# A graph and mixture-of-experts kernel: accumulated expert rows, batched slot tables, and a middle stage with normal rows on ScalarE

## The edit

Four things change. `route` compares 14 columns at a time in bf16 on VectorE, with tile number and lane of a row in separate products; GpSimd has no part in it. The weight of a row is stored behind its normal row (16 columns more) and comes with the gather, so `experts` multiplies by it. In the first MoE the scatter adds into the residual table in DRAM, a group's scatter waits for the one before it, and the filling with zeros is gone; the normal rows are stored twice, once for each choice. The middle stage, now `project_and_split`, loads the finished sum, ScalarE writes the normal rows two tiles ahead of the turning, six PSUM buffers hold the products, the residual is added from PSUM in one operation a tile, and VectorE writes the third piece itself.

```diff
@@ project_nodes, sync @@
-                keep.copies(sp)
-            if zeroed:
-                sp.wait_ge(zm, 1)
-                filled = zero_fill(sp, zeroed, zf, zs)
+                keep.early(sp)
...
-                    sp.dma_start(xn_rows.rearrange("(i p) d -> p i d", p=P)[:, at, :], xn_all[:, at, :]).then_inc(xs, 16)
+                    for rows in xn_rows:
+                        sp.dma_start(rows.rearrange("(i p) d -> p i d", p=P)[:, at, :], xn_all[:, at, :]).then_inc(xs, 16)
@@ combine_and_split, now project_and_split @@
+    HOLD = 6
...
-        po = k.ps(ctx, "mid_products_ps", [P, 2, 512])
+        po = k.ps(ctx, "mid_products_ps", [P, HOLD, 512])
...
             def load(g):
-                if g >= 2:
-                    sp.wait_ge(xa, 2 * (g - 1))
-                for n in range(2):
-                    own = rows[n * S.ROWS:(n + 1) * S.ROWS, :].rearrange("(i p) d -> p i d", p=P)
-                    sp.dma_start(y[:, g % 2, n, :, :], own[:, at(g), :]).then_inc(gt[g], 16)
+                own = rows[g * GROUP * P:(g + 1) * GROUP * P, :].rearrange("(i p) d -> p i d", p=P)
+                sp.dma_start(x_res[:, at(g), :], own).then_inc(xl[g], 16)
@@ scalar @@
-            def weigh(g):
-                act.wait_ge(gt[g], 32)
-                for n in range(2):
-                    for t in tiles(g):
-                        v = y[:, g % 2, n, t % GROUP, :]
-                        last = nc.scalar.activation(v, v, ACT.Copy, scale=weight[:, n, t:t + 1])
-                    last.then_inc(wd, 1)
...
+            def normal(t):
+                j = t % GROUP
+                if t >= GROUP:
+                    act.wait_ge(tp, t + 1 - GROUP)
+                nc.scalar.activation(xn[:, j, :], x_res[:, t, :], ACT.Identity, bias=nm[:, j:j + 1],
+                                     scale=rs[:, j:j + 1]).then_inc(nn, 1)
+
             def products(g):
+                act.wait_ge(rc, 2 * (g + 1))
+                for t in range(g * GROUP, g * GROUP + 2):
+                    normal(t)
                 turned(g * GROUP)
                 for t in tiles(g):
+                    if t + 2 < (g + 1) * GROUP:
+                        normal(t + 2)
                     if (t + 1) % GROUP:
                         turned(t + 1)
                     act.wait_ge(pj, t + 1)
...
             for s in range(NG + 1):
                 if s < NG:
-                    root(s)
-                if s >= 1:
-                    piece(s - 1, 0)
+                    products(s)
                 if s + 1 < NG:
-                    weigh(s + 1)
+                    root(s + 1)
                 if s >= 1:
                     piece(s - 1, 1)
                 if s < NG:
-                    products(s)
-                if s >= 1:
-                    piece(s - 1, 2)
+                    piece(s, 0)
@@ vector @@
-            def add(g):
...
-            def normal(g):
+            def scales(g):
                 dve.wait_ge(rt, g + 1)
                 dve.reciprocal(rs[:, :], sd[:, :]).then_inc(rc, 1)
-                dve.wait_ge(rc, g + 1)
+                dve.wait_ge(rc, 2 * g + 1)
+                dve.scalar_tensor_tensor(out=nm[:, :], in0=mv[:, :, 0], scalar=-1.0, in1=rs[:, :],
+                                         op0=ALU.mult, op1=ALU.mult).then_inc(rc, 1)
+
+            def residual(g):
+                steps = GROUP + 1
                 for t in tiles(g):
...
+                    dve.wait_ge(ev, t + 1)
+                    dve.wait_ge(nn, t + 1)
+                    dve.scalar_tensor_tensor(out=x_res[:, t, :], in0=product(t), scalar=both[:, t:t + 1],
+                                             in1=x_res[:, t, :], op0=ALU.mult, op1=ALU.add).then_inc(xo, 1)
...
+            statistics(0)
             for s in range(NG + 1):
                 if s < NG:
-                    add(s)
-                    statistics(s)
-                if s >= 1:
-                    residual(s - 1)
-                if s < NG:
-                    normal(s)
+                    scales(s)
                 if s >= 1:
                     rest(s - 1, 1)
+                if s + 1 < NG:
+                    statistics(s + 1)
+                if s < NG:
+                    residual(s)
+                if s >= 1:
                     rest(s - 1, 2)
@@ tensor @@
-                    if t >= 2:
-                        pe.wait_ge(ev, t - 1)
+                    if t >= HOLD:
+                        old = t - HOLD
+                        pe.wait_ge(xo, old // GROUP * (GROUP + 1) + old % GROUP + 1)
@@ route, vector @@
-            for m in range(choices * NT):
-                n, i = m // NT, m % NT
-                if m >= RING:
-                    dve.wait_ge(ou, m - RING + 1)
-                ts(ol[:, m % RING, :], C.iota[:, :], lo[:, n, i:i + 1], None, ALU.is_equal)
-                ts(ot[:, m % RING, 0, :], C.iota[:, 0:tiles], hi[:, n, i:i + 1], own[:, n, i:i + 1],
-                   ALU.is_equal, ALU.mult).then_inc(oh, 1)
...
+            for r, (a, b) in enumerate(batches):
+                pairs, n = (b - a) // HITS, r % RING
+
+                def equal(out, row, w):
+                    shape = [P, pairs, w, HITS]
+                    return tt(out, code[:, row, a:b].rearrange("p (u t) -> p u t", t=HITS).unsqueeze(2).to_broadcast(shape),
+                              io_b[:, 0:w, :].unsqueeze(1).to_broadcast(shape), ALU.is_equal)
+                if r >= RING:
+                    dve.wait_ge(ou, batches[r - RING][1])
+                found = of_t[:, n, 0:pairs, :, :]
+                equal(found, 1, tiles).then_inc(of, 1)
+                equal(ol[:, n, 0:pairs, :, :], 0, P)
+                dve.wait_ge(of, r + 1)
+                ts(ot[:, n, 0, 0:pairs, :, :], found, lane[:, 0:1], None, ALU.mult)
+                tt(ot[:, n, 1, 0:pairs, :, :], found, num[:, a:b].rearrange("p (u t) -> p u t", t=HITS).unsqueeze(2)
+                   .to_broadcast([P, pairs, tiles, HITS]), ALU.mult).then_inc(oh, 1)
@@ route, gpsimd @@
-                    pool.tensor_scalar(ot[:, m % RING, 1, :], C.iota[:, 0:tiles], hi[:, n, i:i + 1], weight[:, n, i:i + 1],
-                                       ALU.is_equal, ALU.mult).then_inc(ow, 1)
@@ route, scalar @@
+            for n in range(choices):
+                own = tables[n * S.ROWS:(n + 1) * S.ROWS, width - PAD:width].rearrange("(i p) d -> p i d", p=P)
+                act.wait_ge(wx, n + 1)
+                act.dma_start(own, wide_w[:, n, :, :]).then_inc(stored, 16)
@@ experts, gpsimd @@
             def put(t):
+                if not guard and t:
+
+                    pool.wait_ge(ys[(t - 1) % 2], 16 * Q * ((t - 1) // 2 + 1))
                 for q in range(Q):
...
-                        pool.indirect_dma_start(out=y[:, :], out_offset=at, in_=yo[:, t % 2, q, :],
-                                                in_offset=None).then_inc(ys[t % 2], 16)
...
+                        pool.indirect_dma_start(out=y[:, :], out_offset=at, in_=yo[:, t % 2, q, :], in_offset=None,
+                                                bounds_check=S.N - 1, oob_is_err=False,
+                                                compute_op=ALU.add).then_inc(ys[t % 2], 16)
@@ experts, vector @@
+                dve.tensor_copy(wq[:, b, :], xr[:, b, :, RW - 1]).then_inc(wc, 1)
...
+                    dve.tensor_scalar(v, v, own, None, ALU.mult).then_inc(yd, 1)
@@ Accumulated.late, sync, in the first routing @@
+        for g in range(self.S.NT // GROUP):
+            at = slice(g * GROUP, (g + 1) * GROUP)
+            sp.dma_start(rows[:, at, :], self.x_res[:, at, :]).then_inc(self.rs, 16)
```

More of the change, by code:

```diff
@@ L23 @@
 CH = 16
-ZCOLS = 1024
 SUB = 2
@@ L33 @@
 CHUNKS = P // CHUNK
+PAD = 16
 FAR_DST = -1000000
@@ L1624, in _, with project_and_split @@
                                                 op0=ALU.max, op1=ALU.add))
[L1628 to L1642, removed]
+def project_and_split(k, S, C, T, rows, x_res, z, zb3):
     nc = k.nc
@@ L1689, in tiles, with product, copied @@
             return range(g * GROUP, (g + 1) * GROUP)
+        def product(t):
+            return po[:, t % HOLD, 0:W]
+        def copied(g, n):
+            return 2 * g + 1 if n == 0 else 2 * g + 2
         @block.sync
@@ L1693, in load @@
             def load(g):
[L1694 to L1698 removed]
+                own = rows[g * GROUP * P:(g + 1) * GROUP * P, :].rearrange("(i p) d -> p i d", p=P)
+                sp.dma_start(x_res[:, at(g), :], own).then_inc(xl[g], 16)
             def store(g):
                 out = slice(g * GROUP * P, (g + 1) * GROUP * P)
[L1702 to L1704 removed]
+                sp.wait_ge(pc, copied(g, 1))
+                sp.wait_ge(rr, 2 * g + 2)
                 sp.dma_start(T.zf3[out, :].rearrange("(i p) d -> p i d", p=P),
                              zf3[:, g % 2, :, :, :].rearrange("p i s d -> p i (s d)")).then_inc(zs[g % 2], 16)
[L1708 removed]
+                sp.wait_ge(xo, (GROUP + 1) * (g + 1))
```

(170 more changed lines are left out.)

78 lines of the change are left out of this document (39 added, 39 removed).

## The computation

```python
x = x + gat(layernorm(x), edges)              # 6250 rows of 256, 200000 edges
xn = layernorm(x) * gamma + beta              # first MoE, 8 experts, the best two
w = softmax(top2(xn @ Wr + br))
x = x + sum(w[e] * (gelu(xn @ W1[e] + b1[e]) @ W2[e] + b2[e]) for e in top2)
xn = layernorm(x)                             # middle: dense graph layer
x = x + concat(A @ (xn @ W_f.T), A.T @ (xn @ W_b.T)) + bias   # A has self loops, scaled by degrees
xn = layernorm(x)                             # second MoE, the best one, with a capacity
e, p = argmax_and_prob(softmax(xn @ gate_w + gate_b))
y = (relu(xn @ w1[e] + b1[e]) @ w2[e] + b2[e]) * p * kept
x = x + nan_to_num(y, nan=0, posinf=1e4, neginf=-1e4)
```

## Baseline

| | |
|---|---|
| Time, median of 3 (lowest to highest) | 5199.12 us (5196.4 to 5203.11) |
| Profiled execution: time, span | 5198.01 us, 5196.2 us |
| TensorE busy in the span | 4151.8 us, 80% |
| VectorE busy | 3493.4 us, 67% |
| ScalarE busy | 1649.0 us, 32% |
| GpSimd busy | 2207.2 us, 42% |
| Mean granted TensorE clock | 0.854 |

### Profiler output for the unedited kernel

How to read it: one execution, slowest core, us unless ns; L and a number is a source line. 1 busy time by engine, 2 the same in 40 slices (tenths; PEclk the granted TensorE clock), 3 DMA queues, 4 the chain that set the end, 5 groups by cost and what they waited for, 6 DMA issues and landing times. The chain is left out here.

```text
span 5196.2 us, 88580 instructions
## 1 busy us (share of the span) xinstructions
PE 4151.8 (80%) x27702; PEld 3040.9 (59%) x27703; DVE 3493.4 (67%) x7758; ACT 1649.0 (32%) x2854; POOL 2207.2 (42%) x2243
## 2 busy tenths in 40 slices
PE   3477777777777777765799974699999999958999
PEld 2255555555555555544688863466666666656887
DVE  6366666666566666678655557899999999764444
ACT  1233333333333333323122227333333333231111
POOL 1377777777777777740366640000000000023222
PEclk9678777878777778775899986799999999957999
DMA  4766666666666666644366653365656555463332
GB/s 123 186 164 172 164 172 164 173 163 172 164 171 165 170 166 170 166 118 170 107 200 200 197 176 119 82 95 88 96 86 96 88 93 89 79 195 107 128 127 91
DMA packets 947049, 733.73 MB, mean 141 GB/s; under 512 B 703416, under 2 KB 832243, under 8 KB 944775
## 3 DMA queue, kind: packets, MB, share of 16 engines
q1 hardware_dynamic: 833979, 427.19, 33.6%
q0 software_dynamic: 106192, 296.20, 21.3%
q10 hardware_dynamic: 6652, 7.32, 0.4%
HBM read 485.36 MB, written 92.34 MB: 111 GB/s over the span
## 5 line engine op out<-in xcount | busy, mean ns | idle before, releaser
L1289 POOL DMA_INDIRECT gat_rows<-h_rows,gat_sources x1664 | 1577.5, 948 | 509.3 <-issue 485.3
L1527 PE MATMUL gat_sum_ps<-gat_rows,gat_onehot 128*128 128x265 f32 x3328 | 1167.4, 509 | 3.1 <-DVE gat_rows L1419 2.4
L1527 PEld LDWEIGHTS gat_sum_ps<-gat_rows,gat_onehot 128*128 128x128 f32 x3328 | 791.6, 250 | 190.5 <-issue 4.6
L2056 ACT CAST gnn_z<-build_ps 128x392 bf16<-128x392 f32 x992 | 478.9, 485 | 752.8 <-PE build_ps L2071 752.8
L1998 DVE TENSOR_TENSOR onehot_low<-dense_codes,dense_iota_bf 128x2048 bf16<-128x2048 bf16 x496 | 604.4, 1219 | 2.7 <-PE build_ps L2071 2.7
L2103 PE MATMUL front_ps<-x_res_wide,front_rows 128*128 128x392 bf16 x2976 | 570.9, 328 | 0.0
L2081 PE MATMUL back_ps<-zb_pieces,gnn_z 128*128 128x384 bf16 x3038 | 565.2, 326 | 0.0
L1977 POOL DMA_INDIRECT front_rows<-zf_piece_rows,vrow_nodes x62 | 72.9, 1176 | 1136.8 <-PE front_ps L2103 1126.7
L1419 DVE TENSOR_TENSOR gat_rows<-gat_rows,gat_numerators_ps 128x1024 f32<-128x1024 f32 x416 | 502.1, 1207 | 0.0
L2514 PE MATMUL moe_hidden_ps<-moe_rows_T,moe_w 128*128 128x256 f32 (+1 forms) x1408 | 459.0, 482 | 2.9 <-DVE moe_rows_T L2555 1.3
L1365 DVE TENSOR_TENSOR_SCAN gat_running<-gat_flags,gat_turned_ps 128x128 f32<-128x128 f32 x104 | 43.8, 421 | 605.1 <-PE gat_turned_ps L1500 605.1
(11 more groups left out here) (370 smaller groups left out, 5488.4 us busy)
## 6 DMA issues: line engine op xcount, KB each, us to landing
moe_w<-in_L_ffn_W SPq DMA_DIRECT2D x112, 512.0 KB
gat_targets<-gat_step_targets SPq DMA_DIRECT2D x104, 512.0 KB
moe_w<-in_L_ffn_w SPq DMA_DIRECT2D x32, 1024.0 KB
gat_rows<-h_rows,gat_sources POOLq DMA_INDIRECT x1664
gat_flags<-gat_tile_flags SPq DMA_DIRECT2D x104, 128.0 KB
mid_taken<-moe_rows_out SPq DMA_DIRECT2D x14, 896.0 KB, 7.3
moe_rows_out<-moe_slot_zeros SPq DMA_DIRECT2D x24, 512.0 KB
moe_b<-in_L_ffn_b SPq DMA_DIRECT2D x72, 128.0 KB
```

The lines of the kernel that those rows point to most:

```text
L1289: pool.indirect_dma_start(out=g[:, b, t, :], out_offset=None, in_=T.h[:, :], in_offset=bass.IndirectOffsetOnAxis(ap=idx[:, b, t:t + 1], ax ...
L1527: last = pe.matmul(po[:, s % BANKS, 0:W], o[:, b, s * SUB + t, :], g[:, b, s * SUB + t, :], start=t == 0, stop=t == SUB - 1)
L2056: nc.scalar.copy(AT[:, k % 2, :, CHUNK * c:CHUNK * (c + 1)], pb[:, c % 2, 0:CHUNK * NT].rearrange("p (u h) -> p h u", u=CHUNK)).then_inc(a ...
```

## A guess before measuring

Helpers were taken to bound the routings and middle stage, TensorE the expert stages. From 5199 us, savings of 30, 22 and 45 us and a 5 us charge gave 5107 us, range 5065 to 5160.

## On the chip

New time over old: 0.9836, so faster.

The changed kernel takes 5114.67 us, median of 8 runs (5111.67 to 5115.76), the kernel before, run beside it, 5199.09 us. The ratio is 0.9836, with a 95% interval of 0.9826 to 0.9847: 84.4 us faster.

What follows compares the result with a forecast made beforehand.

Steps and rivals of the forecast that it cites:

- The sign: Whole kernel: faster by over 0.2% with chance 0.87, within 0.2% 0.05, slower 0.08.
- the three places: Where time would be saved: first routing 30 us, second routing 22 us, middle stage 45 us.
- the largest term: Middle stage: less work on ScalarE and VectorE, 130 us in place of 175 us, saving 45 us.
- a wrong bound: Middle stage: TensorE's products (65.8 us) and turns (24.2 us) at a low clock set about 18 us a group.
- the first routing: Slot loop: 98 f32 columns, 58 us, become seven bf16 batches, 28 us; 30 us saved.
- the experts: Expert stages: added VectorE work stays under TensorE; 5 us charged for the tail, where last scatters land one after another.
- the residual that no longer holds back the next group: Middle stage: residual goes from 98 operations to 49 and stops delaying the next group; no separate size given.
- The normal rows on ScalarE: Middle stage: VectorE loses normal rows (16.5 us); ScalarE gains 49 of 0.5 us and keeps about 105 us.
- Second routing: Slot table: GpSimd's 49 columns at 653 ns, 32 us, become four VectorE batches, about 10 us; 22 us saved.
- accumulating scatters would make each group wait 2 us: Expert scatters, strongest opposing case: 56 groups wait 112 us, giving about 5215 us; chance of slower 0.08.
- The extra multiplication: Expert stages: two more VectorE multiplications and a small copy, about 1 us of 9.8 a group, stay under TensorE.

## Looking back

### Why the prediction was right, and where its reasons were wrong

The change made the kernel 84.4 us faster; I had forecast 92 us, 5107 us against the measured 5114.67 us. The sign and the three places were right, one term was mis-sized, and for the largest term I gave a wrong bound. That the sum came so near is partly luck: 12 us too much in the first routing stood against 6 us too little in the middle stage and 4.5 us too much charged to the experts.

**The main cause: a shorter ring of waits in the middle stage.** The ring is the path from a group's last product over the residual, the bias, the normal rows and, before, the second piece to the next group's first product, in which no product is made: 13.1 us before, 7.4 us after. I had written that the weighting, the additions and the normal rows leave ScalarE and VectorE, and that TensorE's products and turns at a low clock then set 18 us a group. Their 90 us are 12.9 us a group; nothing in my sum stood for the other 5 us. I had named the residual that no longer holds back the next group, but without a price, and the second piece not at all. The stage did shrink, by 51.1 us where I had 45 us, and the group from 23.1 to 17.0 us. But the removed work alone gave little: with weighting and sums left out of the kernel before, it gained only 9.6 us, and a group still took 22.4 us. Two changes of order carried the rest, measured with that work gone. The residual follows each tile instead of coming in 14 operations behind the whole group; with that alone put back the kernel lost 22.7 us. The second piece of the last group stands behind the next group's products; with that alone put back it lost 17.8 us. With both put back it lost 41.5 us, and a group took 23.3 us, though the weighting and sums were still gone. That this is nearly the 23.1 us of before is partly chance, since the ring then also carries the third piece's 2 us on VectorE, which it did not before. About 10 us more come from the start of the stage, where first load to first scales took 19.0 us before and 8.8 us after: one table to load, nothing to weigh or add. Leaving the weighting and sums out of the kernel before shortened this start by 7.8 us.

What is not shown is the new order with the weighting and sums kept. In one group of 17.3 us after, ScalarE was busy 13.1 us; with the 5.7 us that a group's weighting took before it would have 18.8 us to do, by estimate. So the order could hardly have brought the group to 17.0 us without that removal, though the removal alone brought 0.8 us a group. The six PSUM buffers stayed in every run from the changed kernel, so their share isn't known.

**Nor is TensorE the bound now.** In one group of 17.3 us it was busy 11.0 us at a granted clock of 0.80, and it idled 6.2 us in one piece between the groups. The ring of residual, bias, third piece and scales still closes there, and inside a group ScalarE sets the pitch of 1.28 us a tile. The clock fell in that idle piece: at its end and behind it (3133.1 to 3137.4 us) it was 0.50, the lower level of 1.2 GHz, and four matmuls of products took 2.07 us; from 3139.2 to 3145.3 us, with TensorE busy since 3134.15 us, it was 1.00, 2.4 GHz, and four took 1.03 us. Taking the third piece off the ring might give up to 2 us a group, an estimate from its two operations of 1.08 us; no run tried it.

**The normal rows on ScalarE cost time.** I had counted the move among the gains, at 0.5 us a row. A row took 599 ns there and 409 ns on VectorE before. With the rows back on VectorE the kernel came to 90.8 us below the kernel before instead of 84.4 us, the tiles followed each other at 1.09 us, and a group took 16.2 us. The move puts work on the engine that sets the pitch. The difference of 6.4 us comes from two sets of runs, each against its own runs of before, and the two intervals of the ratio overlap; the traces are the firmer evidence, with 136.1 us for the stage in place of 140.7 us.

**First routing: the mis-sized term.** I took the old loop for 98 times 322 + 270 ns, 58 us. It ran 44.1 us (2482.9 to 2527.0), 450 ns a column, because durations of neighbouring VectorE operations overlap: one begins before the time of the one ahead has run out.

```profile
2499.75 0.27 DVE L2348 TENSOR_SCALAR moe_onehot_lane<-iota,moe_slot_lane 128x128 f32<-128x128 f32 x1
...
2499.94 0.32 DVE L2349 TENSOR_SCALAR moe_onehot_tile<-iota,moe_slot_tile,moe_token_number 128x112 f32<-128x112 f32 x1
2500.19 0.27 DVE L2348 TENSOR_SCALAR moe_onehot_lane<-iota,moe_slot_lane 128x128 f32<-128x128 f32 x1
```

The new loop took 24.9 us (2484.8 to 2509.7), where I had 28 us. So 18 us were saved, not 30 us. With the one-column loop put back, this routing took its old 75.0 us again.

**Second routing: right.** I had 22 us and it was 20.0 us. With the one-column loop but no GpSimd 9.4 us of it stayed, so that much was GpSimd's 653 ns a column, and 10.6 us the batches.

**Experts: right that they stay hidden.** I had feared that accumulating scatters would make each group wait 2 us. A scatter took 5.6 us to land, a group lasts 9.8 us, GpSimd waited 15.8 us over all 56 groups, and the stage grew by 0.5 us; I had charged 5 us. The extra multiplication (434 ns, twice a group) stayed under TensorE.

### What to carry to other kernels

In a stage where every engine is idle for a part of each group, busy totals don't tell what a removed operation is worth: follow the timeline from the last product of one group to the first of the next, and count only what stands on that path. Moving an operation off it, by letting it follow tile by tile or by putting it behind the next group's first work, may be worth more than deleting others beside it. Then add up each engine's busy time in a group: the shortened path helps only as far as the busiest engine allows, and that is where deleted work counts. And take the length of an unrolled loop from the starts of its instructions, not from the sum of their durations.

### What the runs showed of the hardware

- Durations of neighbouring independent VectorE operations overlap by 70 to 90 ns: two operations of 322 and 270 ns came every 450 ns, which is 142 ns less than their sum, and of two subtractions of 1.09 and 1.08 us the second began 1.00 us behind the first (3179.97 and 3180.97 us before).
- An f32 row of 128x256 took ScalarE 599 ns with a scale and a bias for each partition, and 499 ns with a scale alone (the weighting before). The Trainium skill, page "ScalarE: Activation LUTs", section "What ACT_TABLE_LOAD costs", gives 186 ns + 0.833 ns an element for a fixed scale and bias, and about 93 ns more for each of the two that comes as one value a partition. By its figures that makes about 585 ns with both and 492 ns with one, as estimates; the trace agrees within 3%, with 599 and 499 ns.
- A bf16 VectorE operation on 1568 elements with a scalar for each partition took 620 ns, one with a second tensor 967 ns.
- An accumulating indirect scatter of 128 rows of 1 KB landed in 5.6 us in the median, the plain one in 3.7 us, and its issue cost GpSimd 1753 in place of 1450 ns, each in its own kernel.
- TensorE's granted clock was 0.50 in the last 1 us of an idle piece of 6.2 us and in the 3.2 us of matmuls behind it, and 1.00 later in the same group; four matmuls of 256 columns took 2.07 us and 1.03 us.
